# Residual and selection in one block of programs, with the last mask logits between the selection's products

## The chip, the cores and the metric

The kernel runs on one core of a Trainium2 chip. The metric is device time in microseconds (us) for one execution; lower is better. A core has five engines that run programs of their own and meet through semaphores: TensorE (PE, matrix products into PSUM), VectorE (DVE), ScalarE (ACT), GpSimd (POOL) and SyncE (SP, which here only issues DMA transfers). "SPq" in a row is SP's queue of DMA issues, "PEld" the loading of weights into PE.

## What is computed

Two layers follow each other on a tensor of 8 images, 48 channels, 96 x 96 pixels. The first is a ConvLSTM over the rows in both directions, a projection, a normalization over the batch, and `relu(...) + x`. The second, which the change touches, takes that result as `x`:

```python
logits = _conv1x1(x, w_mask) + b_mask[None, :, None, None]
mask = (logits >= 0).astype(x.dtype)
mask_dilate = _maxpool3x3(mask)
pooled = jnp.mean(x, axis=(2, 3))
s = jax.nn.sigmoid(pooled @ w_sal.T + b_sal)
k = int(round(BUDGET * HID))
thr = lax.top_k(s, k)[0][:, -1:]
vector = (s >= thr).astype(x.dtype)
h = jax.nn.relu(_bn(_conv1x1(x, w_pw1), ...)) * mask_dilate
h = h * vector[:, :, None, None]
h = jax.nn.relu(_bn(_dwconv3x3(h, w_dw), ...)) * mask
...
return x + h
```

So two things are derived from the finished `x`: a mask bit for each pixel (from one weighted sum over 48 channels, the logit), and for each image the choice of 144 of 288 hidden channels (from the mean over all pixels).

## The kernel before

`build` runs six stages in turn: `recurrence`, `projection`, `residual`, `selection`, `gather`, `bottleneck`, where each stage opens an `nc.Block()`: a set of programs, one for each engine it uses. All engines meet at the end of a block before the next one begins. The change touches `residual` and `selection`.

**Layout.** `y` holds the tensor in SBUF: lanes 0 to 47 the channels of images 0 to 3, lanes 64 to 111 those of images 4 to 7, and four "pairs" (image n and n + 4) one after another in the free dimension. A pair has 9216 pixels.

**residual (L585 to L737).** After a short chain on DVE that folds the normalization into a scale and a bias (`step` counts it, ACT takes one square root in it), the tensor goes by in 24 parts of 1536 pixels, ordered by position first and pair second: parts 20 to 23 are the last sixth of pairs 0 to 3. For each part SP loads the original `x` (six buffers), ACT applies the Relu in place (`relued`), DVE adds (`added`) and keeps the part's sum. `prefetch(sp)` then issues five loads that the selection and the gather need (`cst`, `ws`, `bs`, `par`, `w1`; semaphore `loaded`, 16 each). A last reduction on DVE gives `sums`, the sum over the pixels for each channel and image.

PE computes the logits behind the additions, in 18 blocks of 512 pixels. Each block takes 8 matmuls (4 pairs x 2 halves of the lanes), each of which uses a part of the array of 64 rows by 32 columns; a float32 matmul is two instructions, so a block is 16. Three blocks make up one sixth, so PE waits for four more additions before each group of three blocks:

```python
for j in range(BLOCKS):
    if j % 3 == 0:
        pe.wait_ge(added, HB * (j // 3 + 1))
    for pair in range(HB):
        for half in range(2):
            ...
mm.then_inc(logits_done, 1)
```

DVE compares all logits with the limit (L732), which gives `masks`, and SP stores them in four DMAs (L652) that only the bottleneck reads.

**selection (L740 to L858).** The programs, all waits included, in order:

- PE waits for `loaded`, multiplies `sums` by the saliency weights (L835, `ps_s`), then makes a small product that spreads scales (L840, `ps_z`).
- ACT takes three sigmoids of it (L822, `sal`).
- DVE has six small copies into `par` first (L782). Then, for each of 8 images: it spreads the saliencies onto a diagonal (`spread_out`, L788, three instructions, one image ahead, two buffers); PE multiplies by ones, so that every lane has all 288 values (L846, `ps_b`, two buffers); DVE counts for each channel how many are greater (L800, three instructions with a sum, `above`).
- DVE takes `chosen` where fewer than 144 are greater (L804). PE turns that into places (L852 and L856), DVE finishes `place`, scales `par` by `ps_z` and writes `passes`, the number of passes over the bottleneck (1 or 2).

**gather** uses `place` to compact the weights; the **bottleneck** runs over 12 chunks of 8 image rows, and its result is added into the output.

Of the kernel before, what the change touches and what calls it, by code (L numbers as in the profile page):

```python
# [28 lines left out]
F32 = mybir.dt.float32  # L29
# [8 lines left out]
HB = B // 2  # L38
# [543 lines left out]

def residual(nc, shared, y, stats, consts, norms, x_parts, x_copied, sums, folded, prefetch, w_mask, b_mask, mask_rows, masks_stored):  # L585

# [7 lines left out]
    with ExitStack() as ctx:  # L594
# [3 lines left out]
        def sem(name):  # L598
            return ctx.enter_context(nc.semaphore(name))
# [12 lines left out]

        masks = stats[:, 0:BLOCK].bitcast(BF16).rearrange("p (h x) -> p h x", h=2)
        part_sums = sb("part_sums", [P, PARTS])
        ps = ctx.enter_context(nc.psum_tensor("moment_ps", [P, 2], F32))
# [5 lines left out]
        step, averaged, rooted, relued, added = (sem(n) for n in ("step", "averaged", "rooted", "relued", "added"))  # L621
        block = ctx.enter_context(nc.Block())

        def load(sp, i):
# [30 lines left out]
        @block.tensor  # L655
        def _(pe):
            pe.wait_ge(pairing_loaded, 16)
            pe.wait_ge(step, 3)
            nc.tensor.matmul(ps[:], pairing[:], moments[:], start=True, stop=True).then_inc(averaged, 1)
            pe.wait_ge(mask_loaded, 48)  # L660
            for j in range(BLOCKS):
                if j % 3 == 0:
                    pe.wait_ge(added, HB * (j // 3 + 1))
                for pair in range(HB):
                    for half in range(2):
                        lanes = slice(64 * half, 64 * half + 64)
                        mm = nc.tensor.matmul(logits[32 * pair:32 * pair + 32, half, :], w_one[lanes, 31 - j:63 - j],
                                              y[lanes, pair].rearrange("p r w -> p (r w)")[:, BLOCK * j:BLOCK * (j + 1)],
                                              start=(j == 0), stop=(j == BLOCKS - 1), skip_group_check=True)
            mm.then_inc(logits_done, 1)  # L670

        @block.scalar
        def _(act):
            act.wait_ge(step, 6)
            nc.scalar.activation(root[:], tmp[:], ACT.Sqrt).then_inc(rooted, 1)
            act.wait_ge(step, 13)
            for i in range(PARTS):
                at = own(i)
                nc.scalar.activation(at, at, ACT.Relu, bias=folded[:, 1, 7:8],
                                     scale=folded[:, 0, 7:8]).then_inc(relued, 1)  # L680

        @block.vector
        def _(dve):
            count = [0]

            def then(ins):

                count[0] += 1
                ins.then_inc(step, 1)
                dve.wait_ge(step, count[0])  # L690
# [8 lines left out]
            then(nc.vector.tensor_copy(half_stat[:], ps[:]))  # L699

            nc.vector.tensor_copy(nv[:, 3, 7:8], half_stat[:, 0:1]).then_inc(side_step, 1)
            dve.wait_ge(side_step, 1)
# [23 lines left out]
                nc.vector.scalar_tensor_tensor(at, at, 1.0, x_in[i % BUFS][:], ALU.mult, ALU.add,  # L726
                                               accum_out=part_sums[:, i:i + 1]).then_inc(added, 1)
            dve.wait_ge(added, PARTS)
            then(nc.vector.tensor_reduce(sums[:], part_sums[:].rearrange("p (n b) -> p b n", b=HB), AX.X, ALU.add))
            dve.wait_ge(limit_ready, 1)  # L730
            dve.wait_ge(logits_done, 1)
            nc.vector.tensor_scalar(masks, logits[:], limit[:, 1:2], None, ALU.is_ge).then_inc(masks_ready, 1)  # L732

        @block.gpsimd
        def _(pool):
            nc.gpsimd.memset(w_one[:], 0.0).then_inc(one_clear, 1)

def selection(nc, sums, folded, cst, ws, bs, par, loaded, place, passes):  # L740


    with ExitStack() as ctx:
        def sb(name, shape, dt=F32):
            return ctx.enter_context(nc.sbuf_tensor(name, shape, dt))

        def sem(name):
            return ctx.enter_context(nc.semaphore(name))

        ident, ones = cst[:, P:2 * P], cst[:, 2 * P:3 * P]  # L750
        before = cst[:, 3 * P:3 * P + HG]
        sal = sb("sal", [HG, NG, B])
        spread = [sb(f"spread{n}", [HG, NG, HG]) for n in range(2)]
        above = sb("above", [HG, NG, B])
        chosen = sb("chosen", [HG, NG, B])
        scratch = sb("scratch", [HG, NG, HID])
        most = sb("most", [HG, 1])
        scales = sb("scales", [C, C])
        ps_s = ctx.enter_context(nc.psum_tensor("ps_s", [P, NG, B], F32))
        ps_b = [ctx.enter_context(nc.psum_tensor(f"ps_b{n}", [P, 512], F32)) for n in range(2)]  # L760
        ps_p = ctx.enter_context(nc.psum_tensor("ps_p", [P, NG, B], F32))
        ps_z = ctx.enter_context(nc.psum_tensor("ps_z", [P, C], F32))
        ps_t = ctx.enter_context(nc.psum_tensor("ps_t", [P, B], F32))
        scales_ready, scales_spread, w2_scaled = (sem(n) for n in ("scales_ready", "scales_spread", "w2_scaled"))
        dve_did, pe_did, act_did = (sem(n) for n in ("dve_did", "pe_did", "act_did"))
        block = ctx.enter_context(nc.Block())
        d, t = [0], [0]
        marks = {}

        @block.vector  # L770
        def _(dve):
            def do(ins, wait=True):
                d[0] += 1
                ins.then_inc(dve_did, 1)
# [28 lines left out]
            dve.wait_ge(dve_did, d[0])  # L803
            do(nc.vector.tensor_scalar(chosen[:], above[:], float(TOPK), None, ALU.is_lt))  # L804
            marks["chosen"] = d[0]
            dve.wait_ge(pe_did, marks_pe("places", 0))

            do(nc.vector.scalar_tensor_tensor(place[:], ps_p[0:HG], 1.0, chosen[:], ALU.add, ALU.mult))
# [8 lines left out]

        @block.scalar
        def _(act):
            act.wait_ge(pe_did, 1)  # L820
            for g in range(NG):
                nc.scalar.activation(sal[:, g, :], ps_s[0:HG, g, :], ACT.Sigmoid, bias=bs[:, g:g + 1],  # L822
                                     scale=1.0 / PX).then_inc(act_did, 1)

        @block.tensor
        def _(pe):
            def did(mm, name):
                mm.then_inc(pe_did, 1)
                t[0] += 1
                assert t[0] == marks_pe(*name), name  # L830

            pe.wait_ge(loaded, 80)
            for g in range(NG):
                for half in range(2):
                    mm = nc.tensor.matmul(ps_s[0:HG, g, HB * half:HB * half + HB], ws[:, half, g, :], sums[:],  # L835
                                          start=(g == 0 and half == 0), stop=(g == NG - 1 and half == 1),
                                          skip_group_check=True)
            did(mm, ("sal", 0))
            pe.wait_ge(scales_ready, 1)
            nc.tensor.matmul(ps_z[0:HG, :], ones[0:C, 0:HG], scales[:], start=True, stop=True).then_inc(scales_spread, 1)  # L840
            for b in range(B):

                pe.wait_ge(dve_did, marks["spread", b])
                if b >= 2:
                    pe.wait_ge(dve_did, marks["counted", b - 2])
                did(nc.tensor.matmul(ps_b[b % 2][0:HG, 0:HID], ones[0:HG, 0:HG], spread[b % 2][:], start=True, stop=True),  # L846
                    ("spread", b))
            pe.wait_ge(dve_did, marks["chosen"])
            first = True
            for g in range(NG):  # L850
                for k in range(g + 1):
                    nc.tensor.matmul(ps_p[0:HG, g, :], (before if k == g else ones)[0:HG, 0:HG], chosen[:, k, :],  # L852
                                     start=first, stop=(g == NG - 1 and k == g), skip_group_check=True)
                    first = False
            for g in range(NG):
                mm = nc.tensor.matmul(ps_t[0:HG, :], ones[0:HG, 0:HG], chosen[:, g, :], start=(g == 0), stop=(g == NG - 1))  # L856
            did(mm, ("places", 0))


def marks_pe(what, n):  # L860
# [643 lines left out]
def build(nc, x_steps, x_lanes, w_gates, w_kinds, w_proj, norms, consts, w_sal, b_sal, hid, w_pw1, w_mask, b_mask, out):  # L1504
# [4 lines left out]
    with ExitStack() as ctx:  # L1509
# [15 lines left out]
        with ExitStack() as own:  # L1525
# [14 lines left out]
            residual(nc, shared, y, stats, consts, norms, x_parts, x_copied, sums, folded, prefetch, w_mask, b_mask, mask_rows,  # L1540
                     masks_stored)
            selection(nc, sums, folded, cst, ws, bs, par, loaded, place, passes)
# [113 lines left out]
```

## Time and profile before

| | us |
|---|---|
| median of 3 runs | 1755.18 |
| lowest and highest run | 1754.96, 1758.4 |
| the profiled execution | 1758.62 |
| its span in the profile | 1756.7 |
| PE busy | 1627.3 (93%) |
| DVE busy | 1383.0 (79%) |
| ACT busy | 1275.5 (73%) |
| POOL busy | 111.5 (6%) |

A row of a time line gives the start in the span, the busy time, engine, line of the kernel, operation, output and inputs, and after an x how many instructions are merged in it; in brackets stands how long the engine was idle before and what ended that. The name of a buffer stands without its number (`w` is `w1`). The logits' comparison writes into the space of `stats`, so it shows as `stats<-logits`.

### The profile page before, as it was taken

How to read it: one execution, taken by the hardware profiler on the slowest of the kernel's cores; microseconds unless marked ns; L12 is line 12 of the kernel's file. 1: busy time of each engine (PE TensorE's matmuls, PEld its weight loads, DVE VectorE, ACT ScalarE, POOL GpSimd, SP SyncE). 2: the span in 40 equal slices, each digit the busy share in tenths (PEclk: the TensorE clock that was granted, in tenths of full speed). 3: DMA queues.
4: the chain of work that ended last, by engine and by line, in shares of the span. 5: the costliest groups of instructions: out<-in, count | busy, mean ns of one | idle time of the engine just before them, and what ended most of it. 6: DMA issues, size and time to landing. Idle time of an engine off the chain costs nothing. (4 is left out here: it accounts for less than half of the span.)

```text
span 1756.7 us, 43766 instructions
## 1 busy us (share of the span) xinstructions
PE 1627.3 (93%) x16562; PEld 1215.8 (69%) x16562; DVE 1383.0 (79%) x2201; ACT 1275.5 (73%) x2345; POOL 111.5 (6%) x188
## 2 busy tenths in 40 slices
PE   6999999999999999999999875568999999999995
PEld 6999999999999999999999621144333333333332
DVE  5777777777777777777777555966999999999996
ACT  5888888888888888888888644805666666666663
POOL 3000000000000000000100000000000000000000
PEclk9999999999999999999999899658999999999998
DMA  5665665665666656656666498900333333333333
GB/s 146 169 168 157 171 165 159 172 179 163 168 169 167 167 160 162 169 162 167 168 176 166 150 399 318 393 4 25 77 77 78 77 77 77 77 78 74 72 72 71
DMA packets 97100, 256.83 MB, mean 146 GB/s; under 512 B 23049, under 2 KB 29085, under 8 KB 96925
## 3 DMA queue, kind: packets, MB, share of 16 engines
q1 hardware_dynamic: 85496, 219.86, 42.2%
q0 software_dynamic: 10880, 35.40, 9.9%
q8 instruction: 53, 0.87, 0.2%
q10 hardware_dynamic: 644, 0.49, 0.2%
q14 instruction: 27, 0.21, 0.0%
HBM read 127.03 MB, written 85.08 MB: 121 GB/s over the span
## 5 line engine op out<-in xcount | busy, mean ns | idle before, releaser
L287 PE MATMUL gates<-state,w_high 64*128 64x384 f32 x4608 | 505.0, 337 | 0.0
L287 PEld LDWEIGHTS gates<-state,w_high 64*128 64x128 f32 x4608 | 417.0, 185 | 0.0
L1443 DVE SCALAR_TENSOR_TENSOR acc<-shared,acc 128x768 f32<-128x768 f32 x360 | 363.6, 1017 | 21.3 <-ACT acc L1354 11.3
L1221 PE MATMUL psd<-shared 64*64 64x384 f32 x3456 | 300.9, 487 | 11.4 <-ACT h2p L1386 11.4
L287 PE MATMUL gates<-state,w_low 64*128 64x384 f32 x2304 | 267.8, 337 | 0.0
L1221 PEld LDWEIGHTS psd<-shared 64*64 64x64 f32 x3456 | 126.1, 132 | 187.1 <-issue 173.0
L287 PE MATMUL gates<-x_both,w_high 64*128 64x384 f32 x2304 | 237.3, 338 | 13.7 <-ACT w_high L341 13.7
L346 ACT ACTIVATE sig_f<-gates 48x384 f32<-48x384 f32 x384 | 187.2, 488 | 47.0 <-PE gates L287 41.2
L287 PEld LDWEIGHTS gates<-x_both,w_high 64*128 64x128 f32 x2304 | 207.5, 186 | 13.7 <-ACT w_high L341 13.7
L287 PEld LDWEIGHTS gates<-state,w_low 64*128 64x128 f32 x2304 | 209.0, 185 | 0.0
L442 DVE TENSOR_TENSOR h_new<-sig_o,tanh_c 128x384 f32<-128x384 f32 x192 | 107.1, 558 | 122.3 <-ACT tanh_c L364 122.3
L1324 ACT ACTIVATE shared<-ps,shared 128x480 f32<-128x480 f32 (+1 forms) x216 | 150.2, 742 | 65.7 <-PE ps L1190 57.5
L346 ACT ACTIVATE sig_o<-gates 48x384 f32<-48x384 f32 x384 | 187.5, 488 | 7.0
L346 ACT ACTIVATE sig_i<-gates 48x384 f32<-48x384 f32 x384 | 186.1, 485 | 7.0
L346 ACT ACTIVATE tanh_g<-gates 48x384 f32<-48x384 f32 x384 | 185.9, 484 | 6.9
L431 DVE TENSOR_TENSOR i_g<-sig_i,tanh_g 128x384 f32<-128x384 f32 x192 | 107.2, 558 | 93.4 <-ACT tanh_g L346 93.4
L1386 ACT ACTIVATE h2p<-psd,shared 128x384 f32<-128x384 f32 x96 | 59.2, 667 | 131.3 <-PE psd L1221 131.3
L364 ACT ACTIVATE tanh_c<-cell 128x384 f32<-128x384 f32 x192 | 100.8, 525 | 52.7 <-DVE cell L434 52.7
L1443 DVE SCALAR_TENSOR_TENSOR shared<-shared 128x768 f32<-128x768 f32 x120 | 122.1, 1018 | 3.3
L434 DVE TENSOR_TENSOR cell<-f_c,i_g 128x384 f32<-128x384 f32 x192 | 107.2, 558 | 20.1
L395 DVE TENSOR_TENSOR state<-h_new,state 128x384 fp32r<-128x384 f32 x192 | 107.2, 558 | 6.7
L427 DVE TENSOR_TENSOR f_c<-sig_f,cell 128x384 f32<-128x384 f32 x192 | 105.9, 551 | 5.8 <-ACT sig_f L346 5.8
(146 smaller groups left out, 1633.4 us busy)
## 6 DMA issues: line engine op xcount, KB each, us to landing
x_taps<-x_both SPq DMA_DIRECT2D x192, 195.5 KB, 3.2
x_raw<-x_steps SPq DMA_DIRECT2D x192, 192.0 KB, 3.2
h_rows<-h_new SPq DMA_DIRECT2D x168, 192.0 KB, 2.7
h_in<-h_rows SPq DMA_DIRECT2D x42, 768.0 KB, 6.3
x_last<-x_both SPq DMA_DIRECT2D x192, 98.0 KB, 2.8
shared<-x_parts SPq DMA_DIRECT2D x24, 768.0 KB, 9.4
out<-y SPq DMA_DIRECT2D x48, 336.0 KB, 5.4
out<-z POOLq DMA_DIRECT2D x48, 336.0 KB, 5.7
```

The costliest lines, as they stand in the source:

```text
L287: return nc.tensor.matmul(gates[p][d][:, m, 0:NH], w[own, n, m, :], moving[own], start=start, stop=stop)
L346: return nc.scalar.activation(out[at], gates[p][d][col:col + HC, m, 0:NH].rearrange("p (b w) -> p b w", b=HB), func)
L364: nc.scalar.activation(tanh_c[p][:], cell[p][:], ACT.Tanh).then_inc(tc_ready, 1)
L395: nc.vector.tensor_tensor(state[1 - e][:, 1, b, 1:1 + W], h_new[e][:, b], state[1 - e][:, 0, b, 1:1 + W].bitcast(F32), ALU.subtract).then_ ...
L427: nc.vector.tensor_tensor(f_c[p][:], sig_f[p][:], cell[p][:], ALU.mult).then_inc(fc_ready, 1)
L431: nc.vector.tensor_tensor(i_g[p][:], sig_i[p][:], tanh_g[p][:], ALU.mult).then_inc(ig_ready, 1)
L434: nc.vector.tensor_tensor(cell[p][:], f_c[p][:], i_g[p][:], ALU.add).then_inc(cell_ready, 1)
L442: nc.vector.tensor_tensor(h_new[e][:, halves(p)], sig_o[e][:, halves(p)], tanh_c[p][:], ALU.mult).then_inc(h_ready, 1)
L1221: mm = nc.tensor.matmul(psd[64 * m:64 * m + 64, i, 0:NH], wt[own, to:to + 64], h1[own, dy + 4 * m:dy + 4 * m + 4, dx:dx + W], start=(tap = ...
L1324: return nc.scalar.activation(h1[:, first:first + hi - lo, 1:1 + W], ps1[:, bank, 0:(hi - lo) * W].rearrange("p (r w) -> p r w", w=W), ACT ...
L1386: last = nc.scalar.activation(h2p[k % 2][:, i, :], psd[:, i, 0:NH], ACT.Relu, bias=wt[:, col + 1:col + 2], scale=wt[:, col:col + 1])
L1443: nc.vector.scalar_tensor_tensor(a, window(h1d[d % 2], tap), par(D_UNITS[s], TAP + tap), a, ALU.mult, ALU.add).then_inc(acc_done if tap == ...
```

## The change

`selection` is dissolved into `residual`: its tiles, semaphores and programs stand in the same block, so the engines don't meet between the two. Four things are different in what is issued:

1. DVE's reduction to `sums` signals `sums_ready`, on which PE waits, besides `loaded`, before the selection's first product. The two waits of DVE for the logits are gone from here.
2. PE computes the logits of blocks 0 to 14 as before. Of blocks 15 to 17 it computes pairs 0 and 1 when 22 of the 24 additions are done, ahead of its wait for the sums, and pairs 2 and 3 of one block after each of the first three spread products.
3. DVE's comparison of the logits stands behind `chosen`, ahead of the wait for the places. The four stores of SP follow it.
4. The product of the moments writes to the first two columns of `ps_t` in place of a PSUM tile of its own.

The number of products, their sizes and all other instructions stay the same.

```diff
-            then(nc.vector.tensor_reduce(sums[:], part_sums[:].rearrange("p (n b) -> p b n", b=HB), AX.X, ALU.add))
-            dve.wait_ge(limit_ready, 1)
-            dve.wait_ge(logits_done, 1)
-            nc.vector.tensor_scalar(masks, logits[:], limit[:, 1:2], None, ALU.is_ge).then_inc(masks_ready, 1)
+            nc.vector.tensor_reduce(sums[:], part_sums[:].rearrange("p (n b) -> p b n", b=HB), AX.X, ALU.add).then_inc(sums_ready, 1)
...
             do(nc.vector.tensor_scalar(chosen[:], above[:], float(TOPK), None, ALU.is_lt))
             marks["chosen"] = d[0]
+            dve.wait_ge(limit_ready, 1)
+            dve.wait_ge(logits_done, 1)
+            nc.vector.tensor_scalar(masks, logits[:], limit[:, 1:2], None, ALU.is_ge).then_inc(masks_ready, 1)
             dve.wait_ge(pe_did, marks_pe("places", 0))
...
         @block.tensor
         def _(pe):
+            pe.wait_ge(pairing_loaded, 16)
+            pe.wait_ge(step, 3)
+            nc.tensor.matmul(ps, pairing[:], moments[:], start=True, stop=True).then_inc(averaged, 1)
+            pe.wait_ge(mask_loaded, 48)
+
+            def block_of(j, pairs):
+                for pair in pairs:
+                    for half in range(2):
+                        lanes = slice(64 * half, 64 * half + 64)
+                        mm = nc.tensor.matmul(logits[32 * pair:32 * pair + 32, half, :], w_one[lanes, 31 - j:63 - j],
+                                              y[lanes, pair].rearrange("p r w -> p (r w)")[:, BLOCK * j:BLOCK * (j + 1)],
+                                              start=(j == 0), stop=(j == BLOCKS - 1), skip_group_check=True)
+                if j == BLOCKS - 1 and pairs[-1] == HB - 1:
+                    mm.then_inc(logits_done, 1)
+
+            for j in range(BLOCKS - 3):
+                if j % 3 == 0:
+                    pe.wait_ge(added, HB * (j // 3 + 1))
+                block_of(j, range(HB))
+            pe.wait_ge(added, PARTS - 2)
+            for j in range(BLOCKS - 3, BLOCKS):
+                block_of(j, (0, 1))
...
             pe.wait_ge(loaded, 80)
+            pe.wait_ge(sums_ready, 1)
...
                 did(nc.tensor.matmul(ps_b[b % 2][0:HG, 0:HID], ones[0:HG, 0:HG], spread[b % 2][:], start=True, stop=True),
                     ("spread", b))
+                if b < 3:
+                    block_of(BLOCKS - 3 + b, (2, 3))
```

## Rows read from the trace of the kernel before

**Rows 1.** the page, busy share in 40 slices and granted clock in tenths:

```profile
PE   6999999999999999999999875568999999999995
DVE  5777777777777777777777555966999999999996
PEclk9999999999999999999999899658999999999998
```

**Rows 2.** time line around the last sums: start us, us, engine, line:

```profile
1139.40 1.76 DVE L726 SCALAR_TENSOR_TENSOR y<-y,shared 128x1536 f32<-128x1536 f32 x1 [0.19 <-DMA shared<-x_parts]
...
1141.20 0.20 DVE L729 TENSOR_REDUCE sums<-part_sums 128x4 f32<-128x24 f32 x1
...
1141.22 4.81 PE L667 MATMUL logits<-y,w_one 64*32 64x512 f32 x48 [4.79 <-DVE y L726]
...
1146.66 1.28 DVE L732 TENSOR_SCALAR stats<-logits,limit 128x1024 bf16<-128x1024 f32 x1 [5.27 <-PE logits L667]
1147.98 1.39 SPq L652 DMA_DIRECT2D mask_rows<-stats  x4
1149.86 1.28 ACT L822 ACT_TABLE_LOAD   x1 [16.77 <-PEq L594]
...
1149.90 2.06 PE L835 MATMUL ps_s<-sums,ws 128*96 128x4 f32 x12 [3.87 <-PEq L594]
```

**Rows 3.** time line of the selection, same view:

```profile
1151.99 0.57 ACT L822 ACTIVATE sal<-ps_s,bs 96x8 f32<-96x8 f32 x3 [0.85 <-PE ps_s L835]
1152.60 1.16 DVE L788 TENSOR_SCALAR spread<-cst,sal 96x96 f32<-96x96 f32 x6 [2.04 <-ACT sal L822]
...
1153.28 2.23 PE L846 MATMUL ps_b<-spread,cst 96*96 96x288 f32 x4 [0.84 <-DVE spread L788]
...
1154.59 0.51 DVE L800 TENSOR_SCALAR_CACHE_REDUCE scratch<-ps_b,sal 96x288 f32<-96x288 f32 x1 [0.83 <-PE ps_b L846]
...
1156.45 0.51 DVE L800 TENSOR_SCALAR_CACHE_REDUCE scratch<-ps_b,sal 96x288 f32<-96x288 f32 x1
...
1160.15 0.52 DVE L800 TENSOR_SCALAR_CACHE_REDUCE scratch<-ps_b,sal 96x288 f32<-96x288 f32 x1
...
1168.65 0.17 DVE L804 TENSOR_SCALAR chosen<-above 96x24 f32<-96x24 f32 x1
...
1168.88 2.09 PE L852 MATMUL ps_p<-chosen,cst 96*96 96x8 f32 x12 [1.76 <-DVE chosen L804]
...
1172.03 0.18 DVE L808 SCALAR_TENSOR_TENSOR place<-ps_p,chosen 96x24 f32<-96x24 f32 x1 [3.21 <-PE ps_t L856]
...
1173.12 0.14 DVE L816 TENSOR_SCALAR passes<-most 1x1 int32<-1x1 f32 x1
```

**Rows 4.** DMA issues between 1120 and 1160: KB, us to landing:

```profile
w<-w_pw SPq DMA_DIRECT2D x1, 72.0 KB, 9.1
```

**Rows 5.** time line, the burst and the addition before the last two; the last load's issue:

```profile
1132.60 0.43 SPq L1538 DMA_DIRECT2D w<-w_pw  x1
...
1133.62 2.81 PE L667 MATMUL logits<-y,w_one 64*32 64x512 f32 x48 [2.14 <-DVE y L726]
...
1135.55 1.76 DVE L726 SCALAR_TENSOR_TENSOR y<-y,shared 128x1536 f32<-128x1536 f32 x1
```

**Rows 6.** instructions on the logits, 1141 to 1147: ns min/median/max:

```profile
L667 PE MATMUL logits<-y,w_one x48: 590/1057/1059, 1141.2 to 1145.4; 64*32 64x512 f32 x48
```

**Rows 7.** stretches: length, busy of PE, PEld, DVE, ACT, POOL, granted clock, DMA:

```profile
1133.60:1136.40 2.80, 2.78 (x48) 0.82 (x48) 2.62 (x3) 0.00 (x0) 0.00 (x0) 1.00 1.02 419
...
1150.00:1170.00 20.00, 13.44 (x37) 6.71 (x38) 15.80 (x80) 1.72 (x4) 0.00 (x0) 0.50 0.01 2
1196.80:1203.20 6.40, 6.40 (x24) 1.76 (x22) 0.00 (x0) 2.56 (x6) 0.66 (x1) 0.50 0.54 152
```

**Rows 8.** time line, ACT at the head of the residual block:

```profile
1088.52 1.28 ACT L675 ACT_TABLE_LOAD   x1 [1.30 <-PEq L497]
...
1093.59 0.21 ACT L675 ACTIVATE root<-tmp 128x8 f32<-128x8 f32 x1 [3.79 <-DVE tmp L707]
```

More of the change, by code:

```diff
@@ L581, in _, with residual @@
             dve.wait_ge(row_measured, H)
-def residual(nc, shared, y, stats, consts, norms, x_parts, x_copied, sums, folded, prefetch, w_mask, b_mask, mask_rows, masks_stored):
+def residual(nc, shared, y, stats, consts, norms, x_parts, x_copied, sums, folded, prefetch, w_mask, b_mask, mask_rows, masks_stored,
+             cst, ws, bs, par, loaded, place, passes):
     PART = X1_PART
@@ L614, in residual @@
         part_sums = sb("part_sums", [P, PARTS])
-        ps = ctx.enter_context(nc.psum_tensor("moment_ps", [P, 2], F32))
         logits = ctx.enter_context(nc.psum_tensor("logits", [P, 2, BLOCK], F32))
@@ L621, in residual @@
         step, averaged, rooted, relued, added = (sem(n) for n in ("step", "averaged", "rooted", "relued", "added"))
+        ident, ones = cst[:, P:2 * P], cst[:, 2 * P:3 * P]
+        before = cst[:, 3 * P:3 * P + HG]
+        sal = sb("sal", [HG, NG, B])
+        spread = [sb(f"spread{n}", [HG, NG, HG]) for n in range(2)]
+        above = sb("above", [HG, NG, B])
+        chosen = sb("chosen", [HG, NG, B])
+        scratch = sb("scratch", [HG, NG, HID])
+        most = sb("most", [HG, 1])
+        scales = sb("scales", [C, C])
+        ps_s = ctx.enter_context(nc.psum_tensor("ps_s", [P, NG, B], F32))
+        ps_b = [ctx.enter_context(nc.psum_tensor(f"ps_b{n}", [P, 512], F32)) for n in range(2)]
+        ps_p = ctx.enter_context(nc.psum_tensor("ps_p", [P, NG, B], F32))
+        ps_z = ctx.enter_context(nc.psum_tensor("ps_z", [P, C], F32))
+        ps_t = ctx.enter_context(nc.psum_tensor("ps_t", [P, B], F32))
+        ps = ps_t[:, 0:2]
+        sums_ready = sem("sums_ready")
+        scales_ready, scales_spread, w2_scaled = (sem(n) for n in ("scales_ready", "scales_spread", "w2_scaled"))
+        dve_did, pe_did, act_did = (sem(n) for n in ("dve_did", "pe_did", "act_did"))
         block = ctx.enter_context(nc.Block())
+        d, t = [0], [0]
+        marks = {}
         def load(sp, i):
@@ L653, in _ @@
                              masks[32 * pair:32 * pair + BLOCKS]).then_inc(masks_stored, 16)
[L655 to L680, printed above, removed]
         @block.vector
@@ L698, in _ @@
             dve.wait_ge(nv_loaded, 16)
-            then(nc.vector.tensor_copy(half_stat[:], ps[:]))
+            then(nc.vector.tensor_copy(half_stat[:], ps))
             nc.vector.tensor_copy(nv[:, 3, 7:8], half_stat[:, 0:1]).then_inc(side_step, 1)
@@ L728, in _ @@
             dve.wait_ge(added, PARTS)
-            then(nc.vector.tensor_reduce(sums[:], part_sums[:].rearrange("p (n b) -> p b n", b=HB), AX.X, ALU.add))
-            dve.wait_ge(limit_ready, 1)
-            dve.wait_ge(logits_done, 1)
-            nc.vector.tensor_scalar(masks, logits[:], limit[:, 1:2], None, ALU.is_ge).then_inc(masks_ready, 1)
[L734 to L771, printed above, removed]
+            nc.vector.tensor_reduce(sums[:], part_sums[:].rearrange("p (n b) -> p b n", b=HB), AX.X, ALU.add).then_inc(sums_ready, 1)
             def do(ins, wait=True):
@@ L819, in _ @@
         def _(act):
+            act.wait_ge(step, 6)
+            nc.scalar.activation(root[:], tmp[:], ACT.Sqrt).then_inc(rooted, 1)
+            act.wait_ge(step, 13)
+            for i in range(PARTS):
+                at = own(i)
+                nc.scalar.activation(at, at, ACT.Relu, bias=folded[:, 1, 7:8],
+                                     scale=folded[:, 0, 7:8]).then_inc(relued, 1)
             act.wait_ge(pe_did, 1)
@@ L857, in _ @@
             did(mm, ("places", 0))
+        @block.gpsimd
+        def _(pool):
+            nc.gpsimd.memset(w_one[:], 0.0).then_inc(one_clear, 1)
 def marks_pe(what, n):
@@ L1540, in build @@
             residual(nc, shared, y, stats, consts, norms, x_parts, x_copied, sums, folded, prefetch, w_mask, b_mask, mask_rows,
-                     masks_stored)
-            selection(nc, sums, folded, cst, ws, bs, par, loaded, place, passes)
+                     masks_stored, cst, ws, bs, par, loaded, place, passes)
             gather(nc, shared, cst, par, w1, place, folded, packs, packs_stored, passes)
```

## The prediction

> **What bounds the kernel now.** I read the page first. Its slices [rows 1] show three stages: some 58% of the span where the recurrence keeps TensorE (PE) busy, a thin stretch in slices 24 to 27, and the bottleneck stage, where VectorE (DVE) is busy and the chain that ended last runs. The whole change lies in the thin stretch. Nothing of the bottleneck can start before the gather, and nothing of the gather before the selection, so each microsecond taken out of the path here comes off the end. The time line of the stretch then gives the path: the last residual addition, the sums, the last 48 mask products on PE, the comparison on DVE, four stores issued by SyncE (SP), the end of the block, and only then the first product of the selection [rows 2]. Through the selection the path alternates: three sigmoids, three spreads on DVE, a product on PE, counts on DVE [rows 3]. The reader is to see that the selection needs only `sums`, ready at 1141.40 (1141.20 + 0.20), but starts at 1149.90.
>
> The sum is made inside the profiled execution: 1758.62 us, of which 1756.7 is its span and 1.9 lies around it. It was 3.44 above the median of the runs shown, 1755.18; I carry the difference over to the median.
>
> **What is removed.** The 8.50 us from 1141.40 to 1149.90 are [rows 2]: 5.26 until the last logits are there and DVE starts the comparison (1146.66); 1.28 for the comparison and 0.04 to SP; 1.39 for the four issues (to 1149.37); 0.53 for the end of one block and the beginning of the next. All four leave this place.
>
> **What takes their place at the sums.** PE now waits for `sums_ready` and for `loaded`, and both it and DVE do so in this block. The last of the five loads, `w1`, takes 9.1 to land [rows 4] and is issued at 1132.60 [rows 5]: 1141.7, or 1142.1 if the 9.1 count from the end of its issue. This load was hidden behind the logits; now it is what is late, by 0.3 to 0.7. I take 1141.75 for the first product of the selection, a gain of 8.15, in short 8.1. Behind DVE's wait stand one scale and six small copies; in the old trace they fit between 1149.90 and the sigmoids at 1151.99, and their consumers are no nearer now, so they cost nothing. SP's loads and its waits before them stay in their order. The moment product only changes its PSUM tile: nothing.
>
> **The first half of the last logits.** Pairs 0 and 1 of blocks 15 to 17 are now issued once 22 additions are done. The 22nd is the one that starts at 1135.55 and ends at 1137.31 [rows 5]; two more follow. So PE has from 1137.37 to 1141.75, 4.38 us. The price: 48 instructions for three whole blocks took 2.81 at the full clock, 2.4 GHz [rows 5], and 4.81 at the half, 1.2 GHz [rows 2]. Half as many instructions are not half the time. One instruction lasts 1057 ns in the median [rows 6] and 48 of them took 4.81, so the instructions of a block run side by side, one in each of the eight 64x32 parts of the array; with pairs 0 and 1 alone four parts work and four stand idle. I take the whole block's duration for the half: 1.6 (4.81/3) to 1.8 (5.44/3, from 1141.22 to the start of DVE), I use 1.7; the lower bound is 0.8, half the work in half the time. Three blocks are then 2.8 at full clock, hidden in the 4.38; at half clock 5.1 to 5.4, which would delay the sums' product by 0.7 to 1.1. The clock granted at 1133.60 to 1136.40 was 1.00 [rows 7], and PE would now rest 1 us instead of 4.8, so I take full clock and 0; the 1.1 stays a bound.
>
> **The second half, between the products of the selection.** After each of the first three spread products PE gets a half block (8 instructions) for pairs 2 and 3. Before, two such products back to back took 2.23, 1.11 each, and the first alone 1.31 (1153.28 to 1154.59) [rows 3]. DVE is what paces this loop: its counts for images 1 and 3 begin 3.17 and 6.87 after the first product (1156.45 and 1160.15), 1.85 an image [rows 3]. PE therefore had 1.85 - 1.11 = 0.74 to spare per image, and 1.7 does not fit. Behind each half block the next spread product is queued, and DVE's counts wait for that. At half clock, the level of the whole selection (0.50) [rows 7], the fourth product is ready at 1.31 + 3 x (1.11 + 1.7) = 9.74 instead of 6.87: 2.9 late. From image 4 on DVE paces again and nothing more is added, but nothing is made up either, since DVE is full. Bounds: with 0.8 for a half block 1.31 + 3 x 1.91 = 7.04, a delay of 0.2; with every product and every block paying start and end alone, 1.31 + 3 x (1.31 + 1.81) = 10.67, a delay of 3.8. I take 2.9, because DVE saw 1.11 for neighbouring products and nothing in the rows shows full starts between queued ones.
>
> This last point is where a page speaks against the change. The old trace shows no place where full-height products and 64x32 ones alternate every microsecond. The Trainium skill (TensorEngine Tiling (Array Packing), Key Properties) states that a change of tiling mode drains the engine; the new order makes six such changes. By that rule the delay would be the 3.8 just worked out, without it 2.9.
>
> **The comparison for the masks.** It now stands on DVE between `chosen` and the wait for the places. There DVE stood idle for 3.21 (1168.82 to 1172.03) while PE worked [rows 3]; 1.28 fits even if PE ran at twice its clock (1.5). SP's four issues end at about 1168.87 + 1.28 + 0.04 + 1.39 = 1171.6 in old times, before DVE's last instruction at 1173.26, so the block's end doesn't wait for them. If that cover went, it would cost up to 1.3. The stores land well before GpSimd asks for them in the bottleneck. ScalarE (ACT) needs its sigmoid table; see the rivals.
>
> **Sum:** 8.1 - 2.9 = 5.2. In the profiled execution 1758.6 would become 1753.4; on the median 1755.2 - 5.2 = **1750.0**.
>
> **Rivals.**
>
> *The clock rises (B).* Full clock came in bursts where PE had worked on all eight parts; in the old selection, with one product per image, it was 0.50 throughout [rows 7]. With half blocks between them PE is nearly always busy, and that may lift it. Against it: at 1196.80 to 1203.20 PE was busy all of the time, at first with products on half of the rows, and was granted 0.50 [rows 7]. If it rises after the first half block, a product and a half block take 0.56 + 0.94 (2.81/3) = 1.5, less than 1.85, and only the first delay is left: 1.31 + 2.81 - 3.17 = 0.95. Then 8.1 - 1.0 = 7.1: 1748.1.
>
> *Everything at half clock and drained (C).* 3.8 in the loop and 1.1 at the first half: 8.1 - 4.9 = 3.2: 1752.0.
>
> *The table load comes late (D).* In the old block ACT loads the table at 1149.86, at the block's start, ahead of the wait for the product; the same was so for the square root (load at 1088.52, use at 1093.59) [rows 8]. Now the sigmoids follow 24 Relus in the same program. If the load stands behind the wait, 1.28 goes on the path: 5.2 - 1.3 = 3.9: 1751.3. For the early place speaks that both loads of this stretch ran before their waits ended; against it, that both stood at a block's head.
>
> *Slower (F): the parts take turns.* If the four parts of a half block did not run side by side but two by two, a half block would cost 3.4 at half clock. The first half would end 3 x 3.4 - 4.38 = 5.8 too late, the loop 1.31 + 3 x 4.51 - 6.87 = 8.0: 8.1 - 13.8 = -5.7: 1760.9. With x for a half block the loss is (3x - 4.38) + (3x - 2.23), so it decides from x = 2.45. Against it: eight parts ran side by side [rows 6].
>
> *The gain is lost behind (E).* The gather and the first products of the bottleneck run partly at half clock (6.4 us of it at 1196.80) [rows 7]; starting earlier, they may meet one more stretch at one level or the other. I see no mechanism for a sign; it widens the range by some 1.5 either way, and leaves a small chance that the gain is eaten.
>
> **How the numbers follow.** Forecast A 0.42, B 0.25, C 0.16, D 0.08, F 0.05, E 0.04. Predicted is A: 1750.0. The range reaches from B less 1.6 to C plus 1.5: 1746.5 to 1753.5; outside are F, E and the ends of B and C. About 0.2%, 3.5 us, is what a measurement here can tell from no change (the three runs of before spread over 3.4). A, B and D gain more than that: 0.75 faster. C and E: 0.20 same. F: 0.05 slower.
>
> **What would show it.** Right: the first selection product within 0.5 us of the sums; its sigmoids 2.1 later with no table load between; PE without gaps through three half blocks of about 1.7 at clock 0.50; counts of image 3 about 9.8 after the first product; comparison inside DVE's wait for the places; the gather about 5 us earlier and the bottleneck stage as long as before. Wrong: half blocks of 0.9 (B, if the granted clock there is 1.00) or above 2.4 (F), a table load between product and sigmoid (D), a wait on the loads of more than 1 us, or a bottleneck stage of another length.

## The result

| | before | after |
|---|---|---|
| median | 1755.3 (10 runs) | 1748.9 (10 runs) |
| lowest to highest | 1751.34 to 1758.4 | 1744.11 to 1752.13 |
| profiled execution | 1758.62 | 1744.66 |
| its span | 1756.7 | 1742.5 |

The ratio is 0.9959, 95% interval 0.9944 to 0.9973: 4.7 to 9.8 us faster. 1750.0 was forecast, range 1746.5 to 1753.5.

The two spans differ by 14.2 us, more than the runs do. So the first view to take is one of stretches, cut at the end of the sums, at the gather's first instruction and at the bottleneck's first product. Before, then after; columns as in [rows 7]:

```profile
0.00:1141.40 1141.40, 1062.23 (x11386) 990.53 (x11394) 827.46 (x1521) 938.26 (x1855) 69.35 (x131) 0.98 0.64 189
1141.40:1173.80 32.40, 20.09 (x96) 9.62 (x87) 18.27 (x88) 1.86 (x4) 0.03 (x1) 0.55 0.02 5
...
1196.30:1756.70 560.40, 528.95 (x4800) 199.91 (x4800) 524.22 (x528) 333.35 (x474) 40.46 (x50) 0.98 0.34 73
```

```profile
0.00:1136.70 1136.70, 1065.14 (x11402) 990.24 (x11402) 828.56 (x1521) 938.49 (x1856) 68.96 (x131) 0.98 0.64 190
1136.70:1161.10 24.40, 15.79 (x72) 7.20 (x72) 18.37 (x89) 0.57 (x3) 0.00 (x0) 0.71 0.03 7
...
1183.40:1742.50 559.10, 530.00 (x4800) 200.56 (x4800) 524.42 (x528) 333.23 (x474) 40.56 (x50) 0.98 0.34 73
```

The stage that was changed went from 32.4 to 24.4, by 8.0. Another 4.7 lie before the sums, where nothing on the path was changed: over the ten profiles of this study that stretch lasted 1136.7 to 1141.4, with the first profile of the changed kernel at one end and the only one of the kernel before at the other. A second profile of the changed kernel had 1140.3. The gather and the bottleneck make up the last 1.5; over the ten profiles they lasted 21.9 to 23.2 and 558.9 to 561.3. So a single span can't carry this comparison; the stage can, and the runs confirm the sign and roughly the size. The page's slices of the clock show hardly more [rows 1]: one of the thin slices has gone from 5 tenths to 6.

```profile
PEclk9999999999999999999999899668999999999998
```

From here on "the stage" is the time from the end of the reduction to the sums to the gather's first instruction.

The time line of the stage after (same columns as [rows 2]):

```profile
1128.49 1.28 ACT L787 ACT_TABLE_LOAD   x1
...
1136.53 0.20 DVE L724 TENSOR_REDUCE sums<-part_sums 128x4 f32<-128x24 f32 x1
...
1137.36 1.18 PE L824 MATMUL ps_s<-sums,ws 128*96 128x4 f32 x12 [0.84 <-DMA w<-w_pw]
...
1138.58 0.57 ACT L787 ACTIVATE sal<-ps_s,bs 96x8 f32<-96x8 f32 x3 [8.80 <-PE ps_s L824]
...
1139.86 0.91 PE L835 MATMUL ps_b<-spread,cst 96*96 96x288 f32 x2 [1.02 <-DVE spread L742]
...
1140.70 1.93 PE L801 MATMUL logits<-y,w_one 64*32 64x512 f32 x8
...
1142.56 1.26 PE L835 MATMUL ps_b<-spread,cst 96*96 96x288 f32 x2
...
1143.76 1.06 PE L801 MATMUL logits<-y,w_one 64*32 64x512 f32 x8
1143.87 0.51 DVE L754 TENSOR_SCALAR_CACHE_REDUCE scratch<-ps_b,sal 96x288 f32<-96x288 f32 x1 [1.12 <-PE ps_b L835]
...
1144.75 0.73 PE L835 MATMUL ps_b<-spread,cst 96*96 96x288 f32 x2
...
1147.57 0.51 DVE L754 TENSOR_SCALAR_CACHE_REDUCE scratch<-ps_b,sal 96x288 f32<-96x288 f32 x1
...
1156.07 0.17 DVE L758 TENSOR_SCALAR chosen<-above 96x24 f32<-96x24 f32 x1
...
1156.28 1.28 DVE L762 TENSOR_SCALAR stats<-logits,limit 128x1024 bf16<-128x1024 f32 x1
...
1157.59 1.39 SPq L674 DMA_DIRECT2D mask_rows<-stats  x4
...
1159.39 0.18 DVE L765 SCALAR_TENSOR_TENSOR place<-ps_p,chosen 96x24 f32<-96x24 f32 x1 [1.82 <-PE ps_t L847]
...
1161.11 0.21 POOL L915 MEMSET shared<- 128x128 f32 x1 [77.07 <-POOLq L596]
```

Against [rows 2, 3]: sums to first product 0.63 instead of 8.50; first product to first loop product 2.50 instead of 3.38; from there to the fourth image's count 7.71 instead of 6.87; from that count to `chosen` 8.50 as before; `chosen` to the gather 5.04 instead of 5.12. Together 7.87 + 0.88 - 0.84 + 0.08 = 8.0. The clock in this time:

```profile
1133.60:1140.30 6.70, 4.83 (x48) 2.17 (x36) 4.69 (x18) 0.57 (x3) 0.00 (x0) 1.00 0.22 70
1140.50:1143.60 3.10, 3.10 (x11) 0.59 (x10) 1.93 (x9) 0.00 (x0) 0.00 (x0) 0.50 0.03 5
1144.00:1150.00 6.00, 4.29 (x24) 1.13 (x16) 6.00 (x30) 0.00 (x0) 0.00 (x0) 1.00 0.00 0
```

The clock is full (2.4 GHz) through the first half blocks and up to the first loop product, at half (1.2 GHz) for one half block and one product, then full again. Before, it was 0.50 from 1150 to 1170 [rows 7].

### The profile page after: what moved, and what is told of

It reads as the page before. It is cut to its first block and busy times, and to the rows that moved or that the text cites. A ratio compares the mean times of both kernels' runs of the same rounds, so it can differ in the third digit from the quotient of the medians.

```text
span 1742.5 us, 43755 instructions
## 1 busy us (share of the span) xinstructions
PE 1627.3 (93%) x16562; PEld 1214.1 (70%) x16562; DVE 1384.4 (79%) x2201; ACT 1274.4 (73%) x2345; POOL 111.1 (6%) x188
```

## The experiments

The eight kernels ran in two groups of four; each group has its own runs of the kernel before. Every stage below is from the time line of that kernel's profile.

| kernel | stage | sums to first product | median | before | ratio, 95% |
|---|---|---|---|---|---|
| before | 32.4 | 8.50 | 1755.3 | | |
| changed | 24.4 | 0.63 | 1748.9 | 1755.3 | 0.9959 (0.9944 to 0.9973) |
| e1_one_block | 28.4 | 5.13 | 1749.87 | 1753.52 | 0.9982 (0.9971 to 0.9993) |
| e2_halves_first | 25.4 | 3.03 | 1747.82 | 1753.52 | 0.9971 (0.9959 to 0.9983) |
| e3_none_in_loop | 23.2 | 0.23 | 1744.93 | 1753.52 | 0.9945 (0.9929 to 0.9962) |
| e4_whole_in_loop | 26.3 | 0.26 | 1749.22 | 1753.52 | 0.9969 (0.9956 to 0.9981) |
| e5_again | 24.5 | 0.72 | 1747.85 | 1753.07 | 0.9964 (0.9949 to 0.9978) |
| e6_split_loads | 24.6 | 0.14 | 1747.92 | 1753.07 | 0.9962 (0.9948 to 0.9977) |
| e7_last_free | 23.9 | 0.26 | 1748.99 | 1753.07 | 0.9969 (0.9957 to 0.9982) |
| e8_slices | 21.2 | 0.15 | 1745.6 | 1753.07 | 0.9952 (0.994 to 0.9964) |

The ratios follow the stages on the whole, and are mostly one to three microseconds nearer to 1 than the stage's difference; intervals 4 to 6 us wide don't separate neighbours, so the mechanisms below rest on the time lines, one profile for each kernel (two for the changed one).

**One block, everything else as before.** The merged block with logits and comparison ahead of the selection.

```diff
+            dve.wait_ge(limit_ready, 1)
+            dve.wait_ge(logits_done, 1)
+            nc.vector.tensor_scalar(masks, logits[:], limit[:, 1:2], None, ALU.is_ge).then_inc(masks_ready, 1)
...
             marks["chosen"] = d[0]
-            dve.wait_ge(limit_ready, 1)
-            dve.wait_ge(logits_done, 1)
-            nc.vector.tensor_scalar(masks, logits[:], limit[:, 1:2], None, ALU.is_ge).then_inc(masks_ready, 1)
...
-            pe.wait_ge(added, PARTS - 2)
             for j in range(BLOCKS - 3, BLOCKS):
-                block_of(j, (0, 1))
+                if j % 3 == 0:
+                    pe.wait_ge(added, HB * (j // 3 + 1))
+                block_of(j, range(HB))
...
-                if b < 3:
-                    block_of(BLOCKS - 3 + b, (2, 3))
```

> One block of programs, but all logits and their comparison stay ahead of the selection. The stage is read from the end of the reduction to the sums to the first instruction of the gather: 32.4 us before, 24.4 after. Theory (the terms of the 8.5 us add up): only SP's four issues (1.39) and the end of the block (0.53) leave the path, the first selection product starts 6.6 to 6.7 after the sums, the stage is 30.4 to 30.5, plus or minus 1 for the clock. Rival (the end of a block costs nothing by itself, its time is fetched elsewhere): 31 to 32.4, with the first product more than 7.5 after the sums.

```profile
1140.14 0.20 DVE L724 TENSOR_REDUCE sums<-part_sums 128x4 f32<-128x24 f32 x1
...
1141.02 0.22 PEld L801 LDWEIGHTS logits<-y,w_one 64*32 64x32 f32 x8 [0.63 <-issue]
...
1142.73 0.22 PEld L801 LDWEIGHTS logits<-y,w_one 64*32 64x32 f32 x8 [0.63 <-issue]
...
1145.47 1.18 PE L825 MATMUL ps_s<-sums,ws 128*96 128x4 f32 x12
1146.11 1.28 DVE L727 TENSOR_SCALAR stats<-logits,limit 128x1024 bf16<-128x1024 f32 x1 [5.77 <-PE logits L801]
1146.68 0.57 ACT L787 ACTIVATE sal<-ps_s,bs 96x8 f32<-96x8 f32 x3 [14.28 <-PE ps_s L825]
...
1147.88 1.15 DVE L745 TENSOR_SCALAR spread<-cst,sal 96x96 f32<-96x96 f32 x6
```

Measured 28.4, outside both expectations, and the fault was mine: in one block PE doesn't wait for the comparison, it goes from the logits to the selection's product at once (5.13 after the sums, not 6.6). The comparison then runs beside that product and the sigmoids; what it still costs, with the scale and the six copies that stand behind it on DVE, is that the first spread waits until 1147.88, while the sigmoids are done at 1147.25 (1146.68 + 0.57), so 0.6. The two PEld rows are two rounds of weight loads apart, one block: 1.71 at half clock, the 1.7 of the forecast. So half of the 8.0 came with the common block alone: 3.4 of it ahead of the first product (8.50 less 5.13) and 0.6 behind it, where the clock was up once PE had come straight from the logits (the first product took 1.18, not 2.06). The other half (28.4 to 24.4) came with moving the logits.

**Half blocks ahead of the selection.** The three half blocks moved from the loop to right before the first product.

```diff
             pe.wait_ge(sums_ready, 1)
+            for j in range(BLOCKS - 3, BLOCKS):
+                block_of(j, (2, 3))
...
-                if b < 3:
-                    block_of(BLOCKS - 3 + b, (2, 3))
```

> As the changed kernel, but the three half blocks of pairs 2 and 3 are issued before the first product of the selection, not between the spread products. Theory (a half block costs as much as a whole one): the first product comes 2.9 (full clock) to 5.6 (half clock) later than in the changed kernel, the loop is undisturbed, so the fourth count begins 6.9 after the first product of the loop, the stage is 26.5 to 29. Rival (half a block is half the time): 1.3 to 2.7 later, stage 25 to 26.3.

```profile
1137.78 2.78 PE L801 MATMUL logits<-y,w_one 64*32 64x512 f32 x24 [0.73 <-DMA w<-w_pw]
...
1143.00 1.29 PE L837 MATMUL ps_b<-spread,cst 96*96 96x288 f32 x4 [1.03 <-DVE spread L742]
...
1149.32 0.51 DVE L754 TENSOR_SCALAR_CACHE_REDUCE scratch<-ps_b,sal 96x288 f32<-96x288 f32 x1
```

24 instructions take 2.78 at full clock; the 48 of three whole blocks took 2.81 [rows 5]. Half the instructions, the same time. Both totals fell into the rival's ranges all the same: the first product came 2.4 later than in the changed kernel (the rival had 1.3 to 2.7) and the stage is 25.4 (the rival had 25 to 26.3). The reason isn't a cheaper half block. The loads landed 0.3 earlier here, so the first half block started 0.32 after the sums instead of 0.63, and the first loop product was at full clock: DVE had it after 0.76 (1.31 before), and the fourth count came 6.32 after it. By the totals alone this run would have misled; the row decides. Set against the changed kernel the placement costs 2.4 more ahead of the first product and saves 1.4 in the loop (6.32 against 7.71).

**No half blocks in the loop.** They are left out, so pairs 2 and 3 of blocks 15 to 17 are never computed, and the signal for the comparison comes with the last product of pair 1 (not shown in the cut); the rest is the changed kernel.

```diff
-                if b < 3:
-                    block_of(BLOCKS - 3 + b, (2, 3))
```

> As the changed kernel, but the half blocks of pairs 2 and 3 of blocks 15 to 17 are left out (those logits stay unfinished). What the insertion costs in the stage: theory (PE behind a half block holds up DVE's counts): fourth count 6.9 after the first loop product if that product is at half clock, about 6.5 if at full clock, against 7.7 in the changed kernel; stage 23.5 to 23.9, 0.5 to 0.9 less than 24.4. Rival (the insertion costs nothing since DVE was the bound, what differs is the clock): stage 24.2 to 24.6. By the low-clock sum of the prediction it would be 2.9 less, 21.5.

```profile
1143.63 2.23 PE L835 MATMUL ps_b<-spread,cst 96*96 96x288 f32 x4 [1.03 <-DVE spread L742]
...
1150.51 0.51 DVE L754 TENSOR_SCALAR_CACHE_REDUCE scratch<-ps_b,sal 96x288 f32<-96x288 f32 x1
```

The loop has the old rhythm: counts of image 1 3.17 after the first product, that of image 3 6.88. Stage 23.2. The fourth count of the changed kernel is 0.83 later, and its loads landed 0.4 later, which gives the 1.2 between the two. (That is a little below the range expected, by the luck of the loads.) But the 0.83 compares two clocks: the first loop product was at half clock here and mostly at full in the changed kernel (DVE had it after 0.95 there and after 1.32 here). Like with like, the insertion costs 1.3 with that product at half clock (8.20 in e6 below, against 6.88 here) and some 1.2 with it at full (7.71 against the 6.32 of e2, less 0.2 because DVE had it after 0.76 there), not 2.9.

**Whole blocks in the loop.** Nothing of blocks 15 to 17 ahead of the sums; 16 instructions after each of the first three products.

```diff
-            pe.wait_ge(added, PARTS - 2)
-            for j in range(BLOCKS - 3, BLOCKS):
-                block_of(j, (0, 1))
...
                 if b < 3:
-                    block_of(BLOCKS - 3 + b, (2, 3))
+                    block_of(BLOCKS - 3 + b, range(HB))
```

> As the changed kernel, but nothing of blocks 15 to 17 is issued before the sums; a whole block (all four pairs, 16 instructions) follows each of the first three spread products. Theory (eight parts side by side): a whole block there takes what a half block takes, 1.7 to 1.9 at half clock and 0.9 to 1.0 at full, so the loop is as long as in the changed kernel at the same clock. PE rests 4.8 before the sums' product, so that product and the first spread product are at half clock and the stage is 25 to 27.5. Rival (time goes with the number of instructions): 3.4 and 1.9 for a block, stage 28 or more.

```profile
1139.09 2.08 PE L821 MATMUL ps_s<-sums,ws 128*96 128x4 f32 x12 [3.06 <-DMA w<-w_pw]
...
1142.50 1.27 PE L832 MATMUL ps_b<-spread,cst 96*96 96x288 f32 x2 [0.84 <-DVE spread L742]
1143.70 1.96 PE L801 MATMUL logits<-y,w_one 64*32 64x512 f32 x16
1145.59 1.27 PE L832 MATMUL ps_b<-spread,cst 96*96 96x288 f32 x2
...
1149.58 1.09 PE L801 MATMUL logits<-y,w_one 64*32 64x512 f32 x16
1150.60 0.73 PE L832 MATMUL ps_b<-spread,cst 96*96 96x288 f32 x2
```

From the start of a block to the next product: 1.89 for 16 instructions at half clock, 1.02 at full. In the changed kernel it is 1.86 (1140.70 to 1142.56) and 0.99 (1143.76 to 1144.75) for 8. The parts work side by side, and the first half ahead of the sums buys the loop nothing. What it does buy is the clock: here PE had rested before the sums, the first product took 2.08 instead of 1.18, and the stage is 1.9 longer. The fourth count came 9.05 after the first loop product (1151.55), with two blocks of the loop at half clock (0.50 until 1149.0) and the third at full: 2.2 late. This run also shows the half-clock loop of the forecast: 3.09 from the first product to the second (2.81 forecast, 3.12 for the drained bound).

**The changed kernel again.** The same file, for a second profile.

> The changed kernel itself, unaltered, for a second profile. Theory (what differs from execution to execution in this stage is only the granted clock): from the sums to the first product again 0.2 to 0.7, stage between 23.9 (full clock early) and 27.5 (half clock through all three half blocks, fourth count at 10.5 after the first loop product), and every instruction that is at the same clock as in the first profile takes the same. Rival (the stage is fixed, all scatter lies in the recurrence): 24.4 plus or minus 0.2.

Stage 24.5; counts of image 1 and 3 at 4.00 and 7.71 after the first product (4.01 and 7.71 in the first profile), loads 0.72 after the sums (0.63). Both profiles met the same sequence of clock levels, so this second look does not tell how often another one comes; theory and rival expected the same number here, and the run doesn't separate them. The stretch before the sums differed by 3.6 between these two profiles of one kernel.

**Loads split.** Order `ws`, `bs`, `cst`, `par`, `w1`; the first product waits for the first three.

```diff
-                for to, src in ((cst, consts), (ws, w_sal), (bs, b_sal), (par, hid), (w1, w_pw1)):
-                    sp.dma_start(to[:], src).then_inc(loaded, 16)
+                for to, src in ((ws, w_sal), (bs, b_sal), (cst, consts)):
+                    sp.dma_start(to[:], src).then_inc(loaded, 16)
+                for to, src in ((par, hid), (w1, w_pw1)):
+                    sp.dma_start(to[:], src).then_inc(rest_loaded, 16)
...
-            dve.wait_ge(loaded, 80)
+            dve.wait_ge(loaded, 48)
             nc.vector.tensor_scalar(scales[:], ident[0:C, 0:C], folded[0:C, 0, 6:7], None, ALU.mult).then_inc(scales_ready, 1)
+            dve.wait_ge(rest_loaded, 32)
...
-            pe.wait_ge(loaded, 80)
+            pe.wait_ge(loaded, 48)
```

> The five loads are issued in the order ws, bs, cst, par, w1; PE and the first wait of DVE ask for the first three alone, the small copies of DVE for the other two. Theory (the last load, 0.63 us late in the changed kernel, is what the first product waits for): the first product starts 0.05 to 0.1 after the sums, not 0.63, stage 0.5 shorter at the same clock. Rival (landing order is loose, or the saliency weights themselves are late): still 0.3 to 0.6.

```profile
1138.06 0.20 DVE L724 TENSOR_REDUCE sums<-part_sums 128x4 f32<-128x24 f32 x1
...
1138.40 1.35 PE L825 MATMUL ps_s<-sums,ws 128*96 128x4 f32 x12 [1.51 <-DVE sums L724]
...
1141.08 1.27 PE L836 MATMUL ps_b<-spread,cst 96*96 96x288 f32 x2 [0.84 <-DVE spread L743]
...
1149.28 0.51 DVE L755 TENSOR_SCALAR_CACHE_REDUCE scratch<-ps_b,sal 96x288 f32<-96x288 f32 x1
```

The wait is now released by the sums, and the product starts 0.14 after them (0.05 to 0.1 was expected; 0.23 to 0.72 in the kernels where the first thing behind the sums waits for all five loads, e2's half blocks with 0.32 among them). So the late load was real and is gone. The stage did not shrink in this profile (24.6), since the clock fell earlier: the first product took 1.35 instead of 1.18, and the first loop product was at half clock (fourth count at 8.20 instead of 7.71). The runs show no difference to the changed kernel either (0.9962, and 0.9964 for e5 in the same group).

**The last half block at the end of the loop.** After the products of images 0, 1 and 7.

```diff
-                if b < 3:
-                    block_of(BLOCKS - 3 + b, (2, 3))
+                if b in (0, 1, B - 1):
+                    block_of(BLOCKS - 3 + min(b, 2), (2, 3))
```

> Half blocks after the products of images 0, 1 and 7 instead of 0, 1 and 2: the last lies where PE waits for the last counts and chosen. Theory (each half block in the loop at half clock holds DVE up by 1.2, the last one by at most 0.2; at full clock none does): from the first loop product to chosen 15.4 plus 0 to 2.4, with no delay between the fourth count and chosen at either clock beyond 0.2. If the clock rises after the first half block, as in the changed kernel, the stage is as long as there: 24.4 plus or minus 0.3. Rival (fewer half blocks early don't lift the clock): the second one at half clock too, 1.2 longer than if risen.

```profile
1157.70 1.93 PE L801 MATMUL logits<-y,w_one 64*32 64x512 f32 x8
...
1159.30 0.17 DVE L758 TENSOR_SCALAR chosen<-above 96x24 f32<-96x24 f32 x1
...
1159.56 2.09 PE L843 MATMUL ps_p<-chosen,cst 96*96 96x8 f32 x12
```

Stage 23.9, a little below the 24.1 to 24.7 expected; 0.4 of that is the loads (0.26 after the sums instead of 0.63). The last half block, 1.86 at half clock (1157.70 to 1159.56), lets the places' product start 0.09 after `chosen` is done, against 0.06 without it: free, as expected. The second half block was partly at half clock here, for 0.6, and took 1.28 (0.99 in the changed kernel), so the rival, which had all of it at half clock, was right in a small part. The runs don't tell this kernel from the changed one.

**Slices of 128 columns.** With the split loads; `block_of` takes the first and the last column as well.

```diff
-                if b < 3:
-                    block_of(BLOCKS - 3 + b, (2, 3))
+                if b < B - 1:
+                    block_of(BLOCKS - 3 + b // 4, (2, 3), 128 * (b % 4), 128 * (b % 4) + 128)
+                else:
+                    block_of(BLOCKS - 2, (2, 3), 384)
+                    block_of(BLOCKS - 1, (2, 3))
```

> With the split loads; the half blocks are cut into slices of 128 columns, one after each of the first seven spread products (8 instructions each), and 640 columns after the eighth. Theory (a slice costs its columns, 0.43 at half clock, plus 0.15 for each change of tiling, so 1.11 + 0.43 + 0.3 = 1.84 fits into DVE's 1.85): counts every 1.85 from the first to the last at either clock, only the last slice may delay the places, by 0 to 0.6; stage 22.8 to 24. Rival (a change of tiling costs more than 0.15 each way with so short slices, or the 8 weight loads do): counts every 2 to 2.3, stage 24.5 to 27.

```profile
1145.32 0.65 PE L802 MATMUL logits<-y,w_one 64*32 64x128 f32 x8
...
1145.90 1.27 PE L836 MATMUL ps_b<-spread,cst 96*96 96x288 f32 x2
...
1147.04 0.62 DVE L743 TENSOR_SCALAR spread<-cst,sal 96x96 f32<-96x96 f32 x3
...
1147.58 0.51 DVE L755 TENSOR_SCALAR_CACHE_REDUCE scratch<-ps_b,sal 96x288 f32<-96x288 f32 x1
...
1147.72 1.27 PE L836 MATMUL ps_b<-spread,cst 96*96 96x288 f32 x2
...
1149.43 0.51 DVE L755 TENSOR_SCALAR_CACHE_REDUCE scratch<-ps_b,sal 96x288 f32<-96x288 f32 x1
...
1158.21 1.19 PE L847 MATMUL ps_p<-chosen,cst 96*96 96x8 f32 x12
```

```profile
1144.50:1157.00 12.50, 12.50 (x74) 4.15 (x77) 12.38 (x61) 0.00 (x0) 0.00 (x0) 0.50 0.00 1
```

At half clock (0.50) through nearly the whole loop, and still the counts come every 1.85 (1147.58, 1149.43). Early in the loop, a slice took 0.58 from its start to the next product (1145.32 to 1145.90) and the product after it 1.21 to the next slice: 1.79 together, 0.06 under DVE's period. From the product at 1147.72 on PE waits for DVE again: it starts 0.06 after its spread is done (1147.04 + 0.62). The stage is 21.2, below the 22.8 expected: the first loop product was at full clock (0.76), and the clock was up again at the end (1.00 from 1158.20 to 1160.00), so that the places' product takes 1.19 instead of 2.09. With 1745.6 and ratio 0.9952 it is the fastest kernel here that computes everything; its interval still overlaps that of the changed kernel.

## Why the prediction was right, point by point

**What leaves the path: 8.50. Right.** All four terms are gone from between the sums and the first product [rows 2]. What the split of them said is not what each edit is worth: e1 shows that the common block alone gives 4.0 and not the 1.9 of stores and block end, since it also lets the comparison run beside the first product.

**What is late next: `w1`, by 0.3 to 0.7. Right.** 0.63 and 0.72, and 0.23 to 0.32 in e2, e3, e4 and e7; e6 takes it away (0.14). The row of the transfer after, from its issue at 1127.84:

```profile
w<-w_pw SPq DMA_DIRECT2D x1, 72.0 KB, 9.5
```

**First half blocks hidden, at full clock. Right.** But it was close: by the profile PE was done at 1136.52 (1137.36 less 0.84 of rest), 0.2 ahead of the sums, because in this execution the burst of blocks 12 to 14 ran at half clock (0.50 from 1129.00 to 1133.20) and held them back. The price of half a block equal to that of a whole one is shown by e2 (2.78 against 2.81) and e4 (1.89 against 1.86), so F (the parts take turns) is out.

**Second half blocks: 2.9 late. This is the term that was mis-sized.** It measured 0.84 in both profiles of the changed kernel. The step that failed is "at half clock, the level of the whole selection": in the changed kernel one half block and one product were at 0.50, and the clock was back at full for the second half block. Rival B had this, and its 0.95 lies close, but in part by luck. B's delay for image 1 was 1.31 + 2.81 - 3.17, all at half clock; measured were 0.84 for the first product, mostly at full clock, 1.86 for the half block and 1.31 to the count: 4.01. With the first product at half clock (e6) the fourth count was 1.3 late. Five profiles with blocks in the loop (the changed kernel twice, e4, e6, e7) had the clock rise within the loop; those without (before, e1, e2, e3) stayed at 0.50 once it had fallen there. So the rise came with the inserted work, but when it comes isn't explained by these runs: e8, PE as busy, stayed at 0.50 up to its last blocks, and the stretch at 1196.80 that I held against B stayed there too. Had the clock stayed down, the term would by my estimate have been about 3.6 (1.31 + 3 x 3.06 - 6.87, with the 1.20 and 1.86 of the rows after), more than the 2.9. So the price of a round was too low as well: 2.81 in the forecast, 3.06 here and 3.09 in e4, near the 3.12 of rival C. One source is that the 4.81 for 48 instructions was not all at half clock (0.57 from 1141.20 to 1146.00); e1's 48 took 5.37 at 0.50.

**A gain that was not in the sum: 0.88, and 0.4 more in the loop.** The first product and the way to the loop were at full clock too (1.18 instead of 2.06), because the first half blocks now end 0.8 before it, where PE had come out of a rest. e4, without them, is back at 2.08. The 0.4 is the first loop product, which DVE had after 0.95 instead of 1.31; it has already been taken off in the 0.84 above, which would be 1.2 without it. So some 1.2 of the stage's 8.0 come from the clock of these two stretches, and the forecast had none of it.

**Six drains.** The Trainium skill (TensorEngine Tiling (Array Packing), Key Properties) says that changing the tiling mode drains the engine. The rows agree that a change costs: at half clock a product took 1.20 (1.11 between its like) and a half block 1.86, where a block's columns take 1.71 (e1); a slice of 128 columns 0.58 where a quarter of those is 0.43. That is 0.1 to 0.2 a change. It is nearly the whole of what the prediction reckoned for a start and an end apiece: 1.20 + 1.86 = 3.06 for a round against 1.31 + 1.81 = 3.12.

**Comparison, stores, table load: nothing on the path. Right.** The comparison ran from 1156.28 in DVE's wait (which shrank from 3.21 to 1.82 behind it), the stores were issued by 1158.98, well before 1161.11, and `chosen` to the gather took 5.04 (5.12). The sigmoid table was loaded at 1128.49, right behind the last Relu, and ACT then waited 8.80 for PE's product, so D is out.

**The sum.** 5.2 was forecast, the stage gave 8.0, the median of the runs 6.4, the interval 4.7 to 9.8. Set against the forecast, the stage lost 2.1 less in the loop, gained 0.9 at the early products and gave 0.2 less at the loads. That the median, 1748.9, lies only 1.1 from the forecast is in part luck: the sum's mechanism, half clock through the loop, didn't come about, and its error of 2.8 in the stage is offset by the 1.6 that the runs show less than the stage. B's 1748.1 is nearer. The range held because it was drawn to hold B. The 32.4 of the kernel before rests on a single profile. Whether the difference of 1.6 between stage and median is scatter of the other stages or other clock sequences in unprofiled executions was not settled.

## What to carry to other kernels

When work is moved off the path to fill gaps of an engine, price it in rounds and not in instructions: products that use half of the array's parts cost as much as those that use all of them, and splitting a batch by parts doubles it. Cut it instead along the columns, in pieces that fit the slack of the loop (here 0.74 an image), and the loop keeps its rhythm. And read a stage between two events, not the span: here the part ahead of the sums scattered by 4.7 us over ten profiles, and by 3.6 between two of the same kernel, against the 8.0 that the change gave in its own stage. Within a stage compare only pieces at the same clock: the insertion looked like 0.8 and was 1.2 to 1.3.

## What was not expected of the hardware

PE's granted clock was back at 1.00 after one half block and one product at 0.50 (1140.50 to 1143.60) with only four of eight 64x32 parts at work, while in e8, just as busy by its rows (12.50 of 12.50) but with 8 instructions of 128 columns and one product an image, it stayed at 0.50 from 1144.50 to 1157.00 and rose during the 640 columns at the end. At 1196.80 of the kernel before, PE was busy for all of 6.40 us at 0.50 [rows 7]. So a PE that looks busy in the rows isn't always at full clock soon; what decides it is not shown by these runs. The extra cost of alternating 96-row products with 64x32 ones, 0.1 to 0.2 a change, was small enough to do it each microsecond.
